# Another order of the recurrent loop on TensorE, VectorE, ScalarE and GpSimd in a kernel of attention and three stacked recurrences

## What was changed

The order of all pieces in the loop is another one, on four engines. VectorE starts with the cell of layer 1, ends with `ig_fc` of layer 1's next step, and has most pieces of one layer in a row. `hhi` and h are separate pieces. ScalarE has its i, f and g in separate pieces, and takes the gates of layer 1's step a ahead of layer 3's tanh of c. TensorE makes the four products with x of layer 3 in a row, and one and then two and then one of layer 1; the low products of layer 3's second step come at the start of the next turn. The products with the first hidden states of layers 2 and 3 stand at the start of turn 1 and not at the end of turn 0. GpSimd adds layer 1's pair before layer 3's. Products without use, made between steps (`keep_clock`), go from 4 in the first turn and 5, 4 and 8 in turn 16 to 6 in the last turn. The arithmetic is the same.

```diff
-    FIRST_TURN, LAST_TURNS = 4, (5, 4, 8)
+    LAST_TURN = 6
...
-        SPARE_BANK, TURN_BANK, END_BANK = 7, 2, 0
+        SPARE_BANK, END_BANK = 7, 0
...
-            for k in range(NP + 2):
-                if 2 <= k <= NP:
-                    sum3(k - 2)
+            for k in range(NP + 1):
                 if k < NP:
                     sum1(k)
+                if 0 <= k - 1 < NP - 1:
+                    sum3(k - 1)
...
-            def i_f_g(L, t):
+            def i_f(L, t):
+                if not 0 <= t < S:
+                    return
+                act.wait_ge(L.pre, t + 1)
+                nc.scalar.activation(L.gates[:, 0:2, :], pair_cols(L.banks[(t // 2) % 2], 0, 2, t % 2), ACT.Sigmoid,
+                                     scale=unscale).then_inc(L.if_r, 1)
+
+            def g(L, t):
+                if not 0 <= t < S:
+                    return
                 bk, s = L.banks[(t // 2) % 2], t % 2
-                act.wait_ge(L.pre, t + 1)
                 if t == 0:
                     act.wait_ge(state_zero, 1 if L is L1 else 2)
-                nc.scalar.activation(L.gates[:, 0:2, :], pair_cols(bk, 0, 2, s), ACT.Sigmoid,
-                                     scale=unscale).then_inc(L.if_r, 1)
                 nc.scalar.activation(L.g.unsqueeze(1), pair_cols(bk, 3, 4, s), ACT.Tanh,
                                      scale=unscale).then_inc(L.g_r, 1)
 
...
-            for k in range(NP + 2):
-                in1, in2, in3 = k < NP, 1 <= k <= NP, k >= 2
-                a, b = 2 * k, 2 * k + 1
-                if in1:
-                    i_f_g(L1, a)
-                if in2:
-                    rnn(a - 2)
-                if in1:
-                    o(L1, a)
-                if in2:
-                    rnn_high(a - 2)
-                if in1:
-                    tanh_c(L1, a)
-                if in3:
-                    i_f_g(L3, a - 3)
-                if in2:
-                    rnn(b - 2)
-                if in3:
-                    o(L3, a - 3)
-                    tanh_c(L3, a - 3)
-                if in1:
-                    i_f_g(L1, b)
-                if in2 and k < NP:
-                    rnn_high(b - 2)
-                if in1:
-                    o(L1, b)
-                    tanh_c(L1, b)
-                if in2:
-                    i_f_g(L3, b - 3)
-                    o(L3, b - 3)
-                    tanh_c(L3, b - 3)
+            for k in range(0, NP + 3):
+                a = 2 * k
+                rnn_high(a - 3)
+                i_f(L1, a - 1)
+                g(L1, a - 1)
+                o(L1, a - 1)
+                tanh_c(L3, a - 5)
+                tanh_c(L1, a - 1)
+                i_f(L3, a - 4)
+                g(L3, a - 4)
+                o(L3, a - 4)
+                i_f(L1, a)
+                g(L1, a)
+                tanh_c(L3, a - 4)
+                rnn(a - 2)
+                rnn_high(a - 2)
+                o(L1, a)
+                tanh_c(L1, a)
+                rnn(a - 1)
+                i_f(L3, a - 3)
+                g(L3, a - 3)
+                o(L3, a - 3)
...
+            def hidden_high(L, t):
+                if not 0 <= t < S - 1:
+                    return
+                dve.wait_ge(L.tc_r, t + 1)
+                nc.vector.tensor_tensor(L.hhi[:, :], L.gates[:, 2, :], L.tc, ALU.mult).then_inc(L.hhi_r, 1)
+
             def hidden(L, t):
+                if not 0 <= t < S:
+                    return
                 dve.wait_ge(L.tc_r, t + 1)
-                if t < S - 1:
-                    nc.vector.tensor_tensor(L.hhi[:, :], L.gates[:, 2, :], L.tc, ALU.mult).then_inc(L.hhi_r, 1)
                 if t >= 4:
                     dve.wait_ge(L.sum_r, t // 2 - 1)
                 nc.vector.tensor_tensor(L.h[:, t % 4, :], L.gates[:, 2, :], L.tc, ALU.mult).then_inc(L.h_r, 1)
...
-            for k in range(NP + 2):
-                in1, in2, in3 = k < NP, 1 <= k <= NP, k >= 2
-                a, b = 2 * k, 2 * k + 1
-                if in1:
-                    cell_terms(L1, a)
-                if in3:
-                    hidden_low(L3, a - 4)
-                if in1:
-                    cell(L1, a)
-                if in2:
-                    sum2(a - 2)
-                    rnn_split(a - 2)
-                if in1:
-                    hidden(L1, a)
-                if in3:
-                    cell_terms(L3, a - 3)
-                if in1:
-                    hidden_low(L1, a)
+            for k in range(-1, NP + 2):
+                a = 2 * k
+                cell(L1, a)
+                hidden(L3, a - 4)
+                rnn_split(a - 2)
+                hidden_low(L3, a - 4)
+                hidden_high(L1, a)
+                hidden(L1, a)
+                hidden_low(L1, a)
                 if k == 0:
                     weights_low(1)
                 if k == 1:
                     residual(3, slice(EARLY, S), x1_ready)
-                if in3:
-                    cell(L3, a - 3)
-                if in2:
-                    sum2(b - 2)
-                if in3:
-                    hidden(L3, a - 3)
-                if in1:
-                    cell_terms(L1, b)
-                if in3 and k <= NP:
-                    hidden_low(L3, a - 3)
-                if in1:
-                    cell(L1, b)
-                    hidden(L1, b)
-                if k + 1 < NP:
-                    hidden_low(L1, b)
+                sum2(a - 2)
+                sum2(a - 1)
+                cell_terms(L3, a - 3)
+                cell(L3, a - 3)
+                rnn_split(a - 1)
+                cell_terms(L1, a + 1)
+                hidden_high(L3, a - 3)
+                cell(L1, a + 1)
+                hidden(L3, a - 3)
+                hidden_low(L3, a - 3)
+                hidden_high(L1, a + 1)
+                hidden(L1, a + 1)
+                hidden_low(L1, a + 1)
                 if k == 0:
                     residual(2, slice(EARLY, S), x1_ready)
-                if in2:
-                    cell_terms(L3, b - 3)
-                    cell(L3, b - 3)
-                if in2 and k < NP:
-                    rnn_split(b - 2)
-                if in2:
-                    hidden(L3, b - 3)
+                cell_terms(L3, a - 2)
+                cell(L3, a - 2)
+                cell_terms(L1, a + 2)
+                hidden_high(L3, a - 2)
...
+            def next_bias(L, p, half):
+
+                if 0 < p < NP:
+                    if L is L3 and p == 1:
+                        pe.wait_ge(x1_ready, NC)
+                    bias_half(L, p, half)
+
+            def next_rnn_bias(p):
+                if 0 < p < NP:
+                    if p == 1:
+                        pe.wait_ge(x1_ready, NC - 1)
+                    rnn_bias(p)
+
+            def x_products(L, p, gates):
+
+                if L is L1 and 0 < p < NP:
+                    gates_from_x(L, p, gates)
+                if L is L3 and 0 <= p < NP:
+                    pe.wait_ge(sum2_r, 2 * p + 2)
+                    last = gates_from_x(L, p, gates)
+                    if p == 0 and gates[-1] == LAST_X3:
+                        last.then_inc(L.pre, 1)
...
-            for k in range(NP + 2):
-                in1, next1, in2, in3 = k < NP, k + 1 < NP, 1 <= k <= NP, k >= 2
-                again = 2 <= k <= NP
-                a, b = 2 * k, 2 * k + 1
+            for k in range(-1, NP + 2):
+                a = 2 * k
                 if k == 0:
                     pe.wait_ge(v_ready, NC)
                     pe.wait_ge(wlo_ready, 1)
-                if k == 2:
-                    pe.wait_ge(x1_ready, NC)
+                lstm_low(L3, a - 4)
+                if a - 4 == S - 2:
+                    keep_clock(LAST_TURN, END_BANK)
+                next_bias(L1, k, 1)
                 if k == 1:
-                    pe.wait_ge(wlo_ready, len(W_PARTS))
-                    pe.wait_ge(wxs_ready, len(W_PARTS))
-                if again:
-                    rnn_bias(k - 1)
-                if 0 < k < NP:
-                    lstm_high(L1, a)
-                if next1:
-                    bias_half(L1, k + 1, 0)
-                if 0 < k < NP:
-                    lstm_low(L1, a)
-                if next1:
-                    gates_from_x(L1, k + 1, (1,))
-                if k == NP:
-                    keep_clock(LAST_TURNS[0], END_BANK)
-                if k == 1:
-                    rnn_x(0).then_inc(pre2, 1)
-                if again:
-                    rnn_x(k - 1)
-                    rnn_high(a - 2)
-                    rnn_low(a - 2)
-                if next1:
-                    bias_half(L1, k + 1, 1)
-                if again:
-                    bias_half(L3, k - 1, 0)
-                if in3:
-                    lstm_high(L3, a - 3)
-                    lstm_low(L3, a - 3)
-                if in2:
-                    rnn_high(b - 2)
-                    rnn_low(b - 2)
-                if again:
-                    bias_half(L3, k - 1, 1)
```

(70 more changed lines are left out.)

## What the kernel has to compute

```python
def lstm(x, h0, Wx, Wh, b):            # layers 1 and 3
    xW = jnp.einsum('ntd,dg->tng', x, Wx) + b
    def step(carry, xw_t):
        prev_h, prev_c = carry
        i, f, o, g = jnp.split(xw_t + prev_h @ Wh, 4, axis=1)
        next_c = sigmoid(f) * prev_c + sigmoid(i) * tanh(g)
        next_h = sigmoid(o) * tanh(next_c)
        return ((next_h, next_c), next_h)
    ...
def rnn(x, h0, Wx, Wh, b):             # layer 2: h = tanh(h @ Wh + x @ Wx + b)
    ...
x = x + attention(cond_1024, x, ...)
x = x + lstm(x, cond_1024, L1_Wx, L1_Wh, L1_b)
x = x + rnn(x, cond_1024, L2_Wx, L2_Wh, L2_b)
x = x + lstm(x, cond_1024, L3_Wx, L3_Wh, L3_b)
```

## The kernel as it stood

| | |
|---|---|
| median of 3 runs | 122.95 us (122.83 to 123.44) |
| the profiled execution's own time | 122.79 us |
| its span in the profile | 120.9 us |
| PE busy | 111.6 us, 92% |
| PE weight loads (PEld) busy | 90.2 us, 75% |
| DVE busy | 90.6 us, 75% |
| ACT busy | 70.8 us, 59% |
| POOL busy | 24.3 us, 20% |
| mean granted TensorE clock | 0.995 |
| chain that ended last | DVE 50%, PE 20%, ACT 18%, issue 6%, DMA 4% |

### One profiled run, no edit

How to read it: one execution, slowest core, us unless ns; L and a number is a source line. 1 busy time by engine, 2 the same in 40 slices (tenths; PEclk the granted TensorE clock), 3 DMA queues, 4 the chain that set the end, 5 groups by cost and what they waited for, 6 DMA issues and landing times.

```text
span 120.9 us, 3946 instructions
## 1 busy us (share of the span) xinstructions
PE 111.6 (92%) x1485; PEld 90.2 (75%) x1485; DVE 90.6 (75%) x452; ACT 70.8 (59%) x347; POOL 24.3 (20%) x53
## 2 busy tenths in 40 slices
PE   6699999998969999999999999999999999989960
PEld 2244468886959888898988989889898988967620
DVE  0027799993897898889889798898888888896451
ACT  4048659752265675756766576675856766564330
POOL 7843700000101113031120311113031120311110
PEclk9999999999999999999999999999999999999998
DMA  2992600000000000010000000010010010000000
GB/s 66 268 368 74 197 9 8 0 0 0 0 0 5 3 22 27 0 30 0 22 26 2 24 5 22 0 30 22 0 27 0 22 30 0 27 0 24 9 12 22
DMA packets 3934, 4.24 MB, mean 35 GB/s; under 512 B 620, under 2 KB 3020, under 8 KB 3916
## 3 DMA queue, kind: packets, MB, share of 16 engines
q1 hardware_dynamic: 3772, 3.87, 10.4%
q10 hardware_dynamic: 144, 0.13, 0.3%
HBM read 2.90 MB, written 1.05 MB: 33 GB/s over the span
## 4 chain that ended last, share of the span: by engine, by line
DVE 50%; PE 20%; ACT 18%; issue 6%; DMA 4%
DVE ig_fc L572 13%; ACT bank L336 10%; DVE hlo L597 9%; DVE bank L576 8%; DVE hhi L581 5%; PE bank L747 5%; PE bank L664 5%; ACT bank L324 4%; ACT gates L322 4%; DMA wqk<-wqk_in 4%; PE bank L806 4%; DVE probT L431 4%; DVE h L584 3%; DVE x_run L436 3%; PE bank L756 2%
## 5 line engine op out<-in xcount | busy, mean ns | idle before, releaser
L747 PE MATMUL bank<-x_run,WXs 128*128 128x128 f32 x256 | 45.5, 296 | 1.1 <-DVE x_run L436 0.6
L747 PEld LDWEIGHTS bank<-x_run,WXs 128*128 128x128 f32 x256 | 34.6, 192 | 3.3 <-DVE x_run L592 1.1
L336 ACT ACTIVATE bank<-bank 128x64 f32<-128x64 f32 x64 | 13.3, 208 | 23.7 <-DVE bank L576 23.1
L322 ACT ACTIVATE gates<-bank 128x128 f32<-128x128 f32 x64 | 17.7, 276 | 11.4 <-PE bank L762 8.3
L572 DVE TENSOR_TENSOR ig_fc<-gates,bank 128x128 f32<-128x128 f32 x64 | 18.4, 288 | 6.4 <-ACT bank L324 5.0
L756 PE MATMUL bank<-hhi,WHhi 128*128 128x64 f16 x248 | 22.8, 193 | 0.1
L756 PE MATMUL bank<-hhi,WHlo 128*128 128x64 f16 x248 | 22.7, 193 | 0.0
L581 DVE TENSOR_TENSOR hhi<-gates,bank 128x64 f16<-128x64 f32 x62 | 13.8, 222 | 9.2 <-ACT bank L336 4.7
L756 PEld LDWEIGHTS bank<-hhi,WHhi 128*128 128x128 f16 x248 | 19.0, 98 | 1.8 <-DVE hhi L581 1.3
L762 PE MATMUL bank<-hlo,WHhi 128*128 128x64 f16 x248 | 17.7, 194 | 1.1 <-DVE hlo L597 0.2
L756 PEld LDWEIGHTS bank<-hhi,WHlo 128*128 128x128 f16 x248 | 16.9, 98 | 0.5
(11 more groups left out here) (106 smaller groups left out, 163.6 us busy)
## 6 DMA issues: line engine op xcount, KB each, us to landing
xT<-xT_in SPq DMA_DIRECT2D x4, 256.0 KB, 6.0
out<-x_run SPq DMA_DIRECT2D x16, 64.0 KB, 1.6
WH<-wh_in SPq DMA_DIRECT2D x1, 576.0 KB, 6.4
WX<-wx_in SPq DMA_DIRECT2D x1, 576.0 KB, 5.1
wv<-wv_in SPq DMA_DIRECT2D x1, 256.0 KB, 4.5
gb_in<-gate_bias_in SPq DMA_DIRECT2D x1, 144.0 KB, 6.8
small<-small_in SPq DMA_DIRECT2D x1, 130.5 KB, 4.3
wqk<-wqk_in ACTq DMA_DIRECT2D x1, 128.0 KB, 4.5
```

Of the source, the lines that this page charges most:

```text
L322: nc.scalar.activation(L.gates[:, 0:2, :], pair_cols(bk, 0, 2, s), ACT.Sigmoid, scale=unscale).then_inc(L.if_r, 1)
L336: nc.scalar.activation(L.tc, L.c, ACT.Tanh).then_inc(L.tc_r, 1)
L747: last = mm(bank[L.banks[p % 2]][:, g * PB:(g + 1) * PB], WXs[:, L.w0 + g, :], x_of(p), start=False, stop=False, skip_group_check=True)
```

## Expected

The prediction took the two LSTMs' recurrences, with the VectorE and ScalarE queues they share, to bound the kernel. From 122.95 us it took 3.2 us for the turns and 0.8 us at the end: near 118.9 us, range 115.8 to 122.6 us.

## Measured

The kernel now needs 4.5% less time.

The changed kernel takes 117.54 us (median of 4 runs, 117.29 to 120.52) against 122.89 us for the kernel before on the same chip. The ratio is 0.9553, with a 95% interval of 0.9508 to 0.9597: 4.5% faster.

The account below looks back on a forecast made before the run.

Parts of the forecast that it names:

- the recurrences of the two LSTMs set the end: In the loop: the recurrences and shared VectorE and ScalarE queues, no engine's rate, set the 5.16 us turn, 0.66 us of it waits.
- The one wait that the prediction names for it: On ScalarE: idle for 0.48 us ahead of layer 3's tanh of c, with layer 1's next gates queued behind it.
- 4.1 us of issue: On VectorE: its 24 operations of a turn, in the new order, need about 4.1 us, so recurrences stay the limit.
- layer 3's step grows to 2.35 us: In the loop: hidden_high before and hidden after layer 1's cell lengthen layer 3's step from 2.25 us, giving 4.7 us a turn.
- A further 0.25 us a turn: In the loop: added for operations stretched beside GpSimd and queues that never fit exactly, making the turn 4.95 us.
- 15 turns at 0.2 us: In the loop: some 15 turns, each 0.2 us shorter, give back 3.2 us.
- A gain of 0.8 us at the end: At the end: layer 3's step of 2.79 us against 2.25 us is mostly freed, with a little of the step before, for 0.8 us.
- The way to a slower time: On TensorE and VectorE: layers wait in a ring, 0.1 us more a turn, 124.4 us; chance of slower by over 0.5%: 0.15.

## Looking back

### Why the prediction came out as it did

**What the gain is.** The loop's turn of two steps went from 5.17 to 4.78 us (67.15 and 62.17 us for 13 turns), and these are 4.98 us of the 5.2 us by which the span fell. The main cause is that the new orders, together, take more than half of the waits out of the steps of the two LSTMs. Neither kernel is set by an engine's rate alone; each turn is a ring through the two LSTMs, which wait for each other in the queues of three engines. An LSTM step with the engines to itself takes 2.25 us, as layer 3's last ones do, two take 4.50 us. The kernel before spent 0.67 us a turn above that, the changed one 0.28 us. Where the excess of layer 1 lay in the kernel before is seen in its timeline (start us, duration us, engine, line, instruction):

```profile
70.94 0.29 DVE L572 TENSOR_TENSOR ig_fc<-gates,bank 128x128 f32<-128x128 f32 x1
...
71.15 0.22 DVE L597 TENSOR_TENSOR hlo<-h,hhi 128x64 f16<-128x64 f32 x1
...
71.28 0.23 DVE L576 TENSOR_TENSOR bank<-ig_fc 128x64 f32<-128x64 f32 x1
...
71.78 0.22 DVE L581 TENSOR_TENSOR hhi<-gates,bank 128x64 f16<-128x64 f32 x1
...
72.17 0.29 DVE L572 TENSOR_TENSOR ig_fc<-gates,bank 128x128 f32<-128x128 f32 x1
...
72.67 0.22 DVE L576 TENSOR_TENSOR bank<-ig_fc 128x64 f32<-128x64 f32 x1
...
73.00 0.28 PE L762 MATMUL bank<-hlo,WHhi 128*128 128x64 f16 x4
...
73.11 0.69 PE L747 MATMUL bank<-x_run,WXs 128*128 128x128 f32 x4
...
73.31 0.28 ACT L322 ACTIVATE gates<-bank 128x128 f32<-128x128 f32 x1 [0.18 <-PE bank L762]
...
73.55 0.23 DVE L597 TENSOR_TENSOR hlo<-h,hhi 128x64 f16<-128x64 f32 x1
...
74.05 0.28 PE L762 MATMUL bank<-hlo,WHhi 128*128 128x64 f16 x4
...
74.45 0.27 ACT L322 ACTIVATE gates<-bank 128x128 f32<-128x128 f32 x1
...
74.87 0.29 DVE L572 TENSOR_TENSOR ig_fc<-gates,bank 128x128 f32<-128x128 f32 x1
```

The pieces of the second of layer 1's two steps are the `ig_fc` at 72.17 us, its c at 72.67 us, its `hlo` at 73.55 us, its low products at 74.05 us, its i and f at 74.45 us and its next `ig_fc` at 74.87 us. Between `ig_fc` and c stands layer 3's `hlo` (at 72.38 us, for 0.36 us), so c comes 0.50 us behind and not 0.32 us. Most of this is the stretch of that `hlo` beside GpSimd: the one at 71.15 us, in the same place between layer 3's `ig_fc` and c, took 0.22 us, and c came 0.34 us behind. Between `hlo` and the next `ig_fc` pass 1.32 us; in the changed kernel the same stretch takes 1.04 us (71.12 to 72.16 us). Two things stand in the way there: TensorE makes two products with x of layer 1 (73.11 us) ahead of its high and low products, and ScalarE makes layer 3's tanh of c (74.33 us) ahead of its gates. They end at nearly the same time. Layer 3's i and f, which wait for TensorE, start 0.31 us behind its low products (73.00 and 73.31 us); by that, as an estimate, layer 1's could have started at 74.36 us, and the place behind the tanh held them only 0.09 us more. But with TensorE's two products gone the tanh would hold them where they were. In layer 1's first step its `hlo` comes 0.60 us behind its `hhi` (70.55 and 71.15 us), as layer 3's `ig_fc` stands between, where a free step takes 0.38 us. These three excesses, 0.18, 0.28 and 0.22 us, make up the 0.67 us (0.68 us as rounded). Layer 3's chain has the like: from `hhi` at 71.78 us its `hlo` comes 0.60 us behind, with layer 1's `ig_fc` between.

**That it takes all three engines.** With ScalarE's loop alone in its old order the changed kernel took 141.05 us, with VectorE's alone 140.82 us, with TensorE's (and its products without use) alone 126.68 us; the kernel before, with all three old, took 122.7 to 123.1 us beside them. So each pair of new orders is worse than none. The smallest place that was tried shows the size of the lever: layer 3's tanh of c put back ahead of layer 1's gates, one swap, made the turn 5.28 us and the kernel 124.66 us. Taking just those two products with x at 73.11 us out of every turn of the kernel before left it at 123.01 us (one execution), so TensorE's load by itself wasn't what held it. The four products with x of layer 3 in a row are no cause: with one of them moved behind the high products the kernel took 117.74 us. No single piece was moved in the kernel before, nor was GpSimd's new order or the number of products without use tried by itself (the latter stand outside the 13 turns), and which smallest set of moves would carry the gain is open.

**Point by point.**

- That the recurrences of the two LSTMs set the end, with the queues that they share, at 5.16 us a turn with 0.66 us of waits of one layer behind the other: right. The one wait that the prediction names for it, layer 1's gates behind layer 3's tanh on ScalarE, is half of one place: TensorE's two products with x, which it doesn't mention, held the same gates to within 0.09 us.
- That VectorE needs 4.1 us of issue in the new order, so that the recurrences stay the limit: right as far as the turn shows, which stayed above two free steps. VectorE is busy for 4.28 us of the turn of 4.78 us (66.86 to 71.64 us).
- That layer 3's step grows to 2.35 us, as its h stands behind layer 1's c, for 4.7 us a turn: right in kind. In the changed kernel layer 3's `hhi` and `hlo` start 0.54 us apart (67.69 and 68.23 us) against 0.38 us in a free step, and both of its steps take 2.39 us.
- A further 0.25 us a turn for operations stretched beside GpSimd and for queues that don't fit: this is the term of the sum that was mis-sized. The turn is 4.78 us, so at most 0.08 us of it came, and even that lies in layer 3's two longer steps (0.28 us above two free ones). The stretched `hlo` (0.36 us at 72.38 us) was itself a matter of order: in the kernel before the `hlo` operations take 0.22 to 0.37 us, in the changed one all 62 take 0.22 to 0.23 us. So the prediction put on the new order a cost that only the old one had.
- 15 turns at 0.2 us, for 3.2 us (15 x 0.2 is 3.0; the 3.2 comes out with 0.21 us, 5.16 less 4.95): measured 0.38 us a turn, 4.98 us over 13 turns, and 0.44 us more over the first four steps.
- A gain of 0.8 us at the end: partly. Layer 3's last but one step did go from 2.79 to 2.25 us (with TensorE's loop back in its old order it took 2.78 us again, 113.84 to 116.62 us), but layer 3 ran 0.21 us later behind layer 1 in its step 28 (1.57 us behind layer 1's last `ig_fc` before, 1.78 us after), and the end of the span came 0.09 us later behind layer 3's last `ig_fc`; from layer 1's step 30 to the end of the span the gain is 0.21 us.
- The forecast was 118.9 us, 4.0 us below before; it is 117.54 us. The two size errors, 2.2 us too little in the turns and 0.6 us too much at the end, partly cancel, and in the profiled executions the loop also began 0.43 us later; so the total came out nearer than its parts, by luck.
- The way to a slower time, by which the layers' waits close into a ring and lengthen the turn by 0.1 us, didn't happen in the changed kernel. With one engine's loop left in its old order the turn did lengthen, to 5.42 to 6.33 us.

### What to carry to other kernels

Where recurrences share in-order queues, count for each chain how far each pair of its pieces lies apart in the trace, against a step that runs alone; the difference, and not the busy shares, is what a new order can give back. Let one chain's piece stand where the other waits for another engine, and change the order on all engines together: a half-moved order can be far worse than either whole one (141.05 us against 122.89 and 117.54 us here), so a single engine's new order that loses says little about the plan. Pad a hand-made sum for contention only where the new order still has the two instructions side by side.

### What the runs showed of the hardware

VectorE's `hlo` is stretched from 0.22 to 0.36 us when a GpSimd sum is already under way, and isn't when it starts first. GpSimd's two sums of one turn in the kernel before:

```profile
72.21 0.45 POOL L228 TENSOR_TENSOR x_run<-x_run,h 128x128 f32<-128x128 f32 x1 [3.29 <-DVE h L584]
...
73.59 0.49 POOL L223 TENSOR_TENSOR x_run<-x_run,h 128x128 f32<-128x128 f32 x1 [0.93 <-DVE h L584]
```

The `hlo` at 72.38 us, under the first of them, took 0.36 us; that at 73.55 us, 0.04 us ahead of the second, took 0.23 us. In the changed kernel both GpSimd sums of a turn (70.65 and 71.17 us) start right behind an `hlo` (70.61 and 71.12 us), and none is stretched. With VectorE's loop back in its old order a sum started at 70.78 us for 0.45 us and an `hlo` at 70.81 us: that `hlo` took 0.50 us. The Trainium skill, page "SBUF — State Buffer", section "SBUF: two separate sides", says that VectorE with two SBUF inputs and GpSimd take a shared pair of ports as a whole, and that the one that starts first keeps it. The traces agree: both stretched `hlo` end 0.08 us after GpSimd's sum (72.74 and 72.66 us, 71.31 and 71.23 us), however early they started.

ScalarE and VectorE held to their order. With VectorE's loop back in its old order ScalarE stood idle for 0.61 us ahead of layer 1's gates (75.99 us) with layer 3's tanh of c behind them, whose c was done at 75.75 us; the tanh came at 76.41 us. VectorE then stood idle for 0.79 us in front of layer 3's `hhi` (76.67 us) while layer 1's `ig_fc`, whose gates were done at 76.39 us, stood behind it until 76.94 us. The Trainium skill, page "PSUM — Partial Sum Buffer", section "Engine vs sequencer instructions", calls these queues strict FIFO; this trace agrees, with that 0.79 us.
